# Transposing matmuls in the quantiser, base rows loaded ahead of the output copy, and earlier rows for expert five

### Which function is being tuned?

```python
xq = quant_dequant_act_1x128(layernorm(x))      # fp8 grid, one scale for 128 values
wq = quant_dequant_weight_128x128(ctx)          # fp8 grid, one scale for 128x128
x = x + tanh(g_xattn) * einsum('emk,enk->emn', xq, wq)       # x: 4 x 256 x 256
xt = layernorm(x)
top_p, top_i = top_k(softmax(xt @ gate_w), 2)
for k in range(2):                              # cap = 160
    buf = rows of xt sent to (expert, slot); those over cap are dropped
    h = gelu(buf @ w1[e] + b1[e])               # 256 -> 1024
    y = h @ w2[e] + b2[e] + gelu(buf @ wd[e]) @ wu[e]
    out = out + y[e, slot] * keep * top_p[k]
out = out + 0.2 * (gelu(xt @ sw1 + sb1) @ sw2 + sb2 + gelu(xt @ swd) @ swu)
x = x + tanh(g_ffn) * out
```

### Which lines change?

The f32 matmul of each transposed block is marked `is_transpose`. The copy of the first three quarters goes from ScalarE's queue to SyncE's, behind the load-backs; the two last stores go from SyncE's queue to ScalarE's. For unit `LAST - 2` the transposes of the output rows come after the third hidden block and not after the fifth, and VectorE's scaling of them after the first pair of hidden blocks and not after the third.

```diff
@@ sync @@
             for t in range(TB):
                 i = NT - TB + t
                 sp.dma_start(x_sb[:, i, :], acc_rows[i * P:(i + 1) * P, :]).then_inc(base_in[t], 16)
-            for t in range(TB):
-                i = NT - TB + t
-                sp.wait_ge(acc_free, KD * (LAST - 1) + t + 1)
-                sp.dma_start(out_d[i], x_sb[:, i, :]).then_inc(stored, 16)
+            rest = S * (B - 1)
+            sp.dma_start(out_rows[0:rest, :], acc_rows[0:rest, :]).then_inc(stored, 16)
             sp.wait_ge(stored, 16 * (TB + 1))
@@ scalar @@
             gelus(last)
-            act.wait_ge(added[E - 1], 16 * CH)
-            rest = S * (B - 1)
-            act.dma_start(out_rows[0:rest, :], acc_rows[0:rest, :]).then_inc(stored, 16)
+            for t in range(TB):
+                i = NT - TB + t
+                act.wait_ge(acc_free, KD * (LAST - 1) + t + 1)
+                act.dma_start(out_d[i], x_sb[:, i, :]).then_inc(stored, 16)
@@ tensor, transpose_q @@
-                        pe.matmul(spot, total[:, TB * b + t, cut], ident_f[:, :], start=True, stop=False)
+                        pe.matmul(spot, total[:, TB * b + t, cut], ident_f[:, :], start=True, stop=False, is_transpose=True)
                         pe.matmul(spot, const[:, TB * b + t, cut], pos_ident[:, :], start=False, stop=False)
                         last = pe.matmul(spot, const[:, TB * b + t, cut], neg_ident[:, :], start=False, stop=True)
@@ tensor, the loop over units @@
                 up(u + 2, between={} if is_shared(u) else
-                   {4: lambda: expert_rows(u), 6: slot_weights} if u == NQ0 else {4: lambda: expert_rows(u)})
+                   {4: lambda: expert_rows(u), 6: slot_weights} if u == NQ0 else
+                   {2 if u == LAST - 2 else 4: lambda: expert_rows(u)})
@@ vector @@
                 for p in range(PAIRS):
                     split_hidden(u + 2, p)
-                    if p == 2 and u > NQ0:
+                    if p == (0 if u == LAST - 2 else 2) and u > NQ0:
                         expert_rows(u)
```

### What did one profiled run look like?

How to read it: one execution, slowest core, us unless ns; L and a number is a source line. 1 busy time by engine, 2 the same in 40 slices (tenths; PEclk the granted TensorE clock), 3 DMA queues, 4 the chain that set the end, 5 groups by cost and what they waited for, 6 DMA issues and landing times.

```text
span 236.5 us, 4477 instructions
## 1 busy us (share of the span) xinstructions
PE 220.2 (93%) x1674; PEld 210.9 (89%) x1674; DVE 183.3 (78%) x385; ACT 146.2 (62%) x297; POOL 99.2 (42%) x94
## 2 busy tenths in 40 slices
PE   5786998999998999999998999999999999999991
PEld 3465887999998999999988999999999999999991
DVE  2989989998958698869949996894985977965431
ACT  3599969843585594585457575765865855803730
POOL 3240502300068997041001878585540630728520
PEclk9999999999999999999999999999999999999999
DMA  6798101148434405911903938739449248284362
GB/s 217 259 218 227 49 3 44 44 162 261 160 98 106 177 0 144 353 40 35 343 12 75 325 70 241 227 44 306 137 43 345 30 59 329 25 211 47 33 155 100
DMA packets 26124, 34.02 MB, mean 144 GB/s; under 512 B 4492, under 2 KB 22854, under 8 KB 26056
## 3 DMA queue, kind: packets, MB, share of 16 engines
q1 hardware_dynamic: 21016, 26.67, 35.4%
q0 software_dynamic: 3968, 5.25, 13.3%
q10 hardware_dynamic: 1120, 1.84, 2.3%
HBM read 28.77 MB, written 6.55 MB: 149 GB/s over the span
## 4 chain that ended last, share of the span: by engine, by line
PE 43%; DVE 23%; DMA 17%; POOL 5%; ACT 5%; issue 5%; SPq 1%; POOLq 1%; DVEq 0%; ACTq 0%
PE ps L743 13%; PE ps L745 12%; PE ps L744 12%; DMA w_raw<-in_L_ffn_w_dram 8%; POOL acc_rows L718 5%; DVE w_lo L1218 4%; DMA acc_rows<-y_sb,tok_idx 4%; DMA gates<-in_g_ffn_dram 3%; DMA x_sb<-acc_rows 2%; PE ps L955 1%; PE ps L940 1%; DVE power L1137 1%; DVE x_sb L1273 1%; DVE xgt_lo L1282 1%; DVE cq_t L1344 1%
## 5 line engine op out<-in xcount | busy, mean ns | idle before, releaser
L462 ACT ACTIVATE gl<-ps,bias_t 128x320 f32<-128x320 f32 (+1 forms) x96 | 48.5, 510 | 47.3 <-PE ps L745 47.0
L718 POOL DMA_INDIRECT acc_rows<-y_sb,tok_idx x24 | 44.9, 1870 | 61.5 <-DVE y_sb L1296 47.7
L1254 DVE TENSOR_TENSOR h_lo<-gl,h_hi 128x640 fp32r<-128x640 f32 (+1 forms) x48 | 37.2, 779 | 6.9 <-ACT h_hi L447 5.7
L705 POOL DMA_INDIRECT xg<-x_rows,tok_idx x24 | 27.6, 1148 | 33.9 <-DVE tok_idx L1354 19.4
L743 PE MATMUL ps<-xgt_hi,w_hi 128*128 128x320 f32 x128 | 40.4, 316 | 1.3 <-DVE xgt_lo L1282 1.3
L745 PE MATMUL ps<-xgt_hi,w_lo 128*128 128x320 f32 x128 | 39.6, 309 | 0.0
L744 PE MATMUL ps<-xgt_lo,w_hi 128*128 128x320 f32 x128 | 39.6, 309 | 0.0
L1252 DVE CAST h_hi<-gl 128x640 fp32r<-128x640 f32 x32 | 16.3, 509 | 17.5 <-ACT gl L462 17.3
L1218 DVE TENSOR_TENSOR w_lo<-w_raw,w_hi 128x1024 fp32r<-128x1024 f32 x20 | 23.6, 1217 | 5.1 <-ACT w_hi L407 5.1
L743 PEld LDWEIGHTS ps<-xgt_hi,w_hi 128*128 128x128 f32 x128 | 24.1, 188 | 1.8 <-DVE xgt_lo L1282 1.8
L407 ACT ACTIVATE w_hi<-w_raw 128x1024 fp32r<-128x1024 f32 x20 | 20.2, 1052 | 6.7 <-DMA w_raw<-in_L_ffn_w_dram 6.4
(11 more groups left out here) (204 smaller groups left out, 614.3 us busy)
## 6 DMA issues: line engine op xcount, KB each, us to landing
w_raw<-in_L_ffn_w_dram SPq DMA_DIRECT2D x16, 1024.0 KB, 7.0
w_raw<-in_L_ffn_sw_dram SPq DMA_DIRECT2D x4, 1024.0 KB, 7.3
x_sb<-in_x_dram SPq DMA_DIRECT2D x4, 256.0 KB, 4.9
ctx_sb<-in_ctx_dram ACTq DMA_DIRECT2D x4, 256.0 KB, 5.4
x_rows<-x SPq DMA_DIRECT2D x4, 256.0 KB, 2.1
acc_rows<-x_sb SPq DMA_DIRECT2D x4, 256.0 KB, 4.5
wu_raw<-in_L_ffn_wu_dram SPq DMA_DIRECT2D x3, 256.0 KB
out_dram<-acc_rows ACTq DMA_DIRECT2D x1, 768.0 KB, 4.8
```

Of the source, the lines that this page charges most:

```text
L462: act.activation(gl[par][:, f, 0:n], src[:, 0:n], ACT.Gelu, bias=bias_t[:, c:c + 1]).then_inc(gelu_done, 1)
L705: pool.indirect_dma_start(out=xg[0:n, (e % 2) * CH + c, :], out_offset=None, in_=x2_rows[:, :], in_offset=bass.IndirectOffsetOnAxis(ap=tok ...
L718: pool.indirect_dma_start(out=acc_rows[:, :], out_offset=bass.IndirectOffsetOnAxis(ap=tok_idx[0:n, col:col + 1], axis=0), in_=y_sb[0:n, e ...
L1254: dve.tensor_tensor(lo, src, hi.bitcast(f32), ALU.subtract).then_inc(h_split, 1)
```

### How long did it take before?

| what | us |
|---|---|
| median of 3 runs | 238.19 |
| the profiled execution's own time | 238.26 |
| span of the profiled execution | 236.5 |
| TensorE matmul busy | 220.2 (93%) |
| VectorE busy | 183.3 (78%) |
| ScalarE busy | 146.2 (62%) |
| GpSimd busy | 99.2 (42%) |

### What did the forecast say?

The prediction took the second base load, landing 2.25 us after TensorE's last matmul, to set the end, with TensorE's own end unchanged. It summed 238.19 - 2.25 = 235.9 us, counting 0 for the transposing form; range 235.0 to 237.0.

### Did it help?

The kernel now needs 1.4% less time.

The changed kernel takes 235.0 us (median of 4 runs, 234.95 to 235.15); the kernel before took 238.14 us beside it (237.06 to 239.25). The ratio is 0.9855, with a 95% interval of 0.9819 to 0.9892: 3.45 us less (0.0145 x 238.14), where 2.25 us had been forecast. The two medians lie 3.14 us apart, a ratio of 0.9868, which is inside the interval. Every ratio in this document leaves out the executions in the slower of the chip's two states, while the medians and ranges of the experiments are of all executions. The runs of the changed kernel also lie within 0.2 us of each other, those of before within 2.2 us.

The account below looks back on a forecast made before the run.

Parts of the forecast that it names:

- What sets the end: At the kernel's end: the second base load, landing at 233.79, not TensorE, ending at 231.54; gain capped at 2.25 us.
- The earlier scatters: Expert five's rows, scaled near 196.4 not 200.49, scatter some 4 us earlier; load-back near 224 instead of 228.4 us.
- The way to slower: Expert five's scatters meet 1 MB weight loads near 193 to 202 us; TensorE stands over 4 us; about 240 us; slower: 0.03.
- The collision with the copy: At the end, load-backs no longer start with the 768 KB copy; if scatters move nothing, this alone gains about 1.5 us.
- The transposing form: Early stage, before 37 us: shortens 276 ns matmuls, but ScalarE waits for VectorE there; counted 0, at best 0.5 us.

### Why was the prediction right about the tail and wrong about the sum?

The measured 3.45 us has two causes of their own. The earlier rows of expert five, with the queues, are worth 2.24 us: with the whole change but the transposing flag the kernel took 0.9906 of the time before (0.987 to 0.9942). The flag is worth 1.17 us: with the flag alone the kernel took 0.9951 (0.993 to 0.9972), because its shorter instruction stream took an instruction fetch out of the end of a weight load. The prediction had the first, 2.25 us, and counted the second as nothing. So it said 235.9 us and the median is 235.0, at the lower edge of the range of 235.0 to 237.0; by the ratio, 0.9855 x 238.19 = 234.7 us, the time lies below it.

**What sets the end: right.** The prediction said that the second base load, landing at 233.79 us, ended 2.25 us after TensorE, and that with the load out of the way TensorE would set the end. In the changed kernel VectorE's last addition waits for TensorE, and the tail's share came out at 2.24 us. That it meets the forecast to 0.01 us is luck: its interval goes from 1.4 to 3.1 us, and the medians give 1.93 us. In the two profiles the last addition begins 3.32 us earlier, of which 2.31 us is the wait for the load.

**The earlier scatters: right.** It put the scaling of expert five's rows at 196.4 us and the load-back near 224 us. Measured were 195.31 and 222.2 us, in a kernel whose TensorE was by then 1.0 us early, so 196.3 and 223.2 us on the time scale of the kernel before. With this part alone the kernel took 0.9924 of the time before (0.989 to 0.9958). The way to slower that it named, scatters that meet the weight loads near 193 to 202 us and make them late, did not come: ScalarE's next splits of weights began at 200.63 and 202.84 us without a wait, where it had been 201.64 and 203.84, as far ahead as everything else there.

**The collision with the copy: wrong, at no cost to the sum.** It said that if the scatters moved nothing, the new order of the queues would still gain about 1.5 us. With the queues alone changed the ratio was 0.9987 (0.995 to 1.0023). The loads were faster, but the copy, begun at 229.75 us, then ran beside the last stores, and the time from the last addition to the end of the span rose from 2.1 to 3.8 us. The step overlooked that a copy of 4.7 us begun so late must collide with something. Only with the scatters early is there room for it.

**The transposing form: the step that failed.** The prediction said: "I count 0, at best 0.5 us", because in the early stage ScalarE waits for VectorE and not for TensorE. As to that stage it was right: up to 123.8 us TensorE gained nothing; with the flag alone it ran 0.1 us earlier there, in the changed kernel 0.2 us later. (Nor did the flag shorten the 276 ns matmuls, as the prediction said; it halved their number: for the rows there are 16 of 278 ns in the median in place of 32 of 276 ns.) The gain arose at 124 us, in a part of the kernel that the change does not touch. ScalarE began on the weights at 120.82 us, 1.25 us later than in the changed kernel, VectorE's split was late, and TensorE stood and slipped back by 1.2 us between 123.8 and 129.6 us.

What shows that this is the cause are the two opposite experiments. With as many instructions taken out of the dummy matmuls and no transposing form, the kernel took 0.9948 of the time before. With the flag, and the same number of instructions put back by splitting another matmul in two, it took 1.0005. The packets of the kernel before tell the same: no data of that load began between 118.5 us and 119.107 us, and the fetch ended at 119.123 us. So does the spread: with the shorter stream the runs lie within 0.2 to 0.7 us, with the longer one they are spread over 2.2 to 3.5 us. A fetch that meets a load's end in some executions and misses it in others would do that, but each kernel has one trace, so this is inferred.

The Trainium skill (Runtime: NRT & Kernel Launch, Instruction fetch mechanics) says that an engine's instruction memory is refilled in blocks of 16 KiB through a DMA queue of its own, and calls the cost of a block boundary mostly hidden. The 13 packets of 0.21 MB on queue 8 agree with the block; that the cost is hidden holds for TensorE itself, which was busy throughout each fetch from 80 to 208 us, but not for the weight load beside it, whose late share cost TensorE 1.2 us.

**The clock: no part in the gain.** In the profile of the changed kernel the granted clock was 0.66 on average from 20 to 30 us, half (the lower level, 1.2 GHz) from about 20.4 to 27 us, where it had been 1.00 before. In the 10.3 us ahead of that, TensorE's matmuls had been busy for 6.1 us, and for 7.6 us in the same stretch before the change. The time was not longer for it: VectorE and ScalarE had no wait for TensorE beyond 0.16 us, and another execution of the changed kernel, granted 1.00 throughout, took 235.04 us where this one took 234.97. The views by stretch, 20 to 30 us, before and then after. The columns are the stretch and its length, busy us of PE, PEld, DVE, ACT and POOL, the granted clock, the DMA share and GB/s:

```profile
20.00:30.00 10.00, 8.50 (x84) 7.65 (x82) 9.41 (x29) 10.00 (x27) 4.03 (x14) 1.00 0.36 113
```

```profile
20.00:30.00 10.00, 9.17 (x73) 7.51 (x71) 9.41 (x29) 9.84 (x25) 4.03 (x14) 0.66 0.35 113
```

VectorE's 9.41 us are the same and ScalarE's 10.00 and 9.84 hardly differ. The Trainium skill (TensorE: Matmul & The Clock Gate, PE-mode transpose) says that for the clock a transpose does not count as a busy TensorE in the way that other matmuls do. The traces lean that way and do not settle it: the clock fell to half in this stage in two of the three kernels with the flag and in none of the five without it, but with the flag alone, with the same instructions in this stage and TensorE's matmuls busy for 6.4 us in the same 10.3, it stayed at 1.00.

What stays open: the trace does not name the DMA engine of a fetch or of the late share. That they are the same is inferred from the late share's start as the fetch ends, and from the two experiments. Nor is it clear why the fetches near 100 and 118 us moved by only 0.9 to 1.4 us when the later ones moved by 2.4 to 4.5. With the shorter stream the fetch near 119 us begins just as the load's data ends (118.993 and 118.990 us in the changed kernel), so it may itself have waited for the load.

### What carries over to other kernels?

Two transfers that meet at the end are not parted by ordering them: look at what the second one will meet next, and bring the work that releases both forward. Count instructions as well as time: a change that removes instructions from one engine moves all of its later fetches, and where a load gates the work with no slack, a fetch at the load's end can cost or give back half a per cent far from the edit. A wide spread of otherwise equal runs may be a hint of such a coincidence: here it was 2.2 to 3.5 us with the collision and 0.2 to 0.7 us without.

### What did the runs show of the hardware?

- A packet of instructions is 16 KB and took 0.9 to 1.8 us in the kernels before and after, 1.0 us at 118.1 us; TensorE's came about every 17 us in the busy stage, and 64 instructions fewer moved them by 2.4 to 4.5 us from 134 us on.
- A weight load whose last packets met such a fetch landed 9.25 us after its issue; with the fetch out of the way, in the kernel with the flag alone, it took 8.09 us.
- An f32 matmul of 128x128 by an identity leaves two matmul records and two weight loads of about 190 ns in the trace; with the transposing flag it is one of each, with a weight load of 140 ns.
- Where a fetch began during one DMA issue of SyncE near 50 us, the issue was long: 1.89 us in the kernel before, with a fetch at 49.7 us, and 1.93 and 1.94 us in two other kernels. In the five kernels whose fetch came later (at 56.5 us in the changed kernel) the issue took 0.53 to 0.54 us. It was off the path that sets the end.
